# Scan preparation of the Mamba directions: products of du split between GpSimd and VectorE, all four logs in PSUM

## The diff under test

VectorE runs all four `prepare` steps before the first `complete`. GpSimd makes the products of chunks 0 and 1, VectorE those of chunks 2 and 3 after the four completions. All four logs are written over z in PSUM, that of chunk 3 too, which went to SBUF. TensorE turns chunk 2 before chunk 3. ScalarE reads the turned chunks 0, 1 and 2, after the decays; VectorE reads chunk 3. The copy of the last rows moves behind the first |z| and exponential.

```diff
@@ -1927,32 +1927,30 @@
                         dh, c, z = chunk(n)
                         dve.wait_ge(held, n + 1)
                         dve.wait_ge(ln_made, n + 1)
-                        v.tensor_tensor(DT[:, dh, c], DT[:, dh, c] if n == 3 else z, U[:, dh, c],
+                        v.tensor_tensor(DT[:, dh, c], z, U[:, dh, c],
                                         ALU.add).then_inc(sp_made, 1)
+
+                    def product(n):
+                        dh, c, z = chunk(n)
+                        dve.wait_ge(sp_made, n + 1)
+                        v.tensor_tensor(DU[:, dh, c], DT[:, dh, c], XC[:, dh, c], ALU.mult).then_inc(du_made[n], 1)
 
                     prepare(0)
                     prepare(1)
                     prepare(2)
-                    complete(0)
                     prepare(3)
-                    complete(1)
-                    complete(2)
-                    complete(3)
-                    dve.wait_ge(sp_made, 4)
-                    v.tensor_tensor(DU[:, 0, W2:2 * W2], DT[:, 0, W2:2 * W2], XC[:, 0, W2:2 * W2],
-                                    ALU.mult).then_inc(du_made[3], 1)
-
-                    def read_du(turned, dh, m, banks):
-                        dve.wait_ge(du_turned, turned)
-                        return v.tensor_scalar(DUT[:, dh, 8 * m:8 * (m + 1), :],
-                                               banks.rearrange("p g (t c) -> p (g t) c", c=P), 1.0, None, ALU.mult)
-
-                    read_du(1, 1, 0, low[:, 0:2, :]).then_inc(first_read, 1)
+                    for n in range(4):
+                        complete(n)
+                    product(2)
+                    product(3)
+
                     dve.wait_ge(b_turned, 1)
                     dve.wait_ge(x_stored, 16)
                     mask_b(v, R, BT, own, 0)
                     mask_b(v, R, BT, own, 1)
-                    read_du(3, 0, 1, low[:, 0:2, :])
+                    dve.wait_ge(du_turned, 4)
+                    v.tensor_scalar(DUT[:, 0, 8:16, :], low[:, 0:2, :].rearrange("p g (t c) -> p (g t) c", c=P),
+                                    1.0, None, ALU.mult)
 
                 @block.gpsimd
                 def _(pool):
@@ -1961,7 +1959,7 @@
                     for g in range(GROUPS):
                         u = by_sequence(U[:, 0, g * GROUP:(g + 1) * GROUP])
                         nc.gpsimd.memset(u[:, :, rim], 0.0).then_inc(rim_made, 1)
-                    for n in range(3):
+                    for n in range(2):
                         dh, c = 1 - n // 2, slice(n % 2 * W2, (n % 2 + 1) * W2)
                         pool.wait_ge(sp_made, n + 1)
                         nc.gpsimd.tensor_tensor(DU[:, dh, c], DT[:, dh, c], XC[:, dh, c],
@@ -2018,10 +2016,10 @@
                     mm.then_inc(b_turned, 1)
                     pe.wait_ge(sp_made, 3)
                     turn_du(1, pp[0][:, 0:2, :])
+                    pe.wait_ge(sp_made, 4)
+                    turn_du(2, pp[0][:, 2:4, :])
                     pe.wait_ge(first_read, 1)
                     turn_du(3, low[:, 0:2, :])
-                    pe.wait_ge(sp_made, 4)
-                    turn_du(2, pp[0][:, 2:4, :])
 
                 @block.scalar
                 def _(act):
@@ -2049,7 +2047,6 @@
                         if g:
                             copy_rows(g - 1)
                     a.activation(AN[:, :, :], AN[:, :, :], ACT.Exp).then_inc(a_made, 1)
-                    copy_rows(GROUPS - 1)
 
                     for n in range(4):
                         dh, m = 1 - n // 2, n % 2
@@ -2059,24 +2056,27 @@
                         a.activation(DU[:, dh, c], z, ACT.Abs).then_inc(abs_made, 1)
                         act.wait_ge(abs_made, n + 1)
                         a.activation(DU[:, dh, c], DU[:, dh, c], ACT.Exp, scale=-1.0).then_inc(e_made, 1)
+                        if n == 0:
+                            copy_rows(GROUPS - 1)
                     for n in range(4):
                         dh, m = 1 - n // 2, n % 2
                         c = slice(m * W2, (m + 1) * W2)
                         act.wait_ge(e_made, n + 1)
-                        if n < 3:
-                            act.wait_ge(held, n + 1)
-                        a.activation(DT[:, dh, c] if n == 3 else pp[dh][:, 2 * m:2 * m + 2, :].rearrange("p g n -> p (g n)"),
+                        act.wait_ge(held, n + 1)
+                        a.activation(pp[dh][:, 2 * m:2 * m + 2, :].rearrange("p g n -> p (g n)"),
                                      DU[:, dh, c], ACT.Ln, bias=1.0).then_inc(ln_made, 1)
 
                     def read_du(turned, dh, m, banks):
                         act.wait_ge(du_turned, turned)
-                        a.activation(DUT[:, dh, 8 * m:8 * (m + 1), :], banks.rearrange("p g (t c) -> p (g t) c", c=P), ACT.Copy)
+                        return a.activation(DUT[:, dh, 8 * m:8 * (m + 1), :],
+                                            banks.rearrange("p g (t c) -> p (g t) c", c=P), ACT.Copy)
 
                     act.wait_ge(an_made, 1)
                     act.wait_ge(sp_made, 1)
                     scan_decays(a, DA, DT, AN, 0, rest)
+                    read_du(1, 1, 0, low[:, 0:2, :]).then_inc(first_read, 1)
                     read_du(2, 1, 1, pp[0][:, 0:2, :])
-                    read_du(4, 0, 0, pp[0][:, 2:4, :])
+                    read_du(3, 0, 0, pp[0][:, 2:4, :])
 
         UNITS = 64
         PAIRS = UNITS // 2
```

## What the kernel has to compute

```python
def selective_scan(u, dt, A, Bm, Cm, Dskip):
    dA = jnp.exp(dt[..., None] * A)
    dBu = (dt * u)[..., None] * Bm[:, :, None, :]
    def step(h, inp):
        dA_t, dBu_t, C_t = inp
        h = dA_t * h + dBu_t
        return (h, jnp.einsum('bdn,bn->bd', h, C_t))
    ...
def _one_dir(x, cw, cb, xpw, dpw, dpb, A_log, Dskip):
    xc = jax.nn.silu(causal_conv1d(x, cw, cb))
    proj = xc @ xpw.T
    dt_r, Bm, Cm = jnp.split(proj, [DT_RANK, DT_RANK + D_STATE], axis=-1)
    dt = jax.nn.softplus(dt_r @ dpw.T + dpb)
    A = -jnp.exp(A_log)
    return selective_scan(xc, dt, A, Bm, Cm, Dskip)
```

## Baseline

| what | value |
|---|---|
| time, median of 3 runs | 3019.13 us (3012.09 to 3020.03) |
| profiled execution, its own time | 3015.68 us |
| span of its trace | 3013.9 us |
| VectorE (DVE) busy | 2201.1 us, 73% |
| TensorE (PE) busy | 2341.8 us, 78% |
| ScalarE (ACT) busy | 1404.8 us, 47% |
| GpSimd (POOL) busy | 1108.8 us, 37% |
| mean granted TensorE clock | 0.889 |

### One profiled run, no edit

One profiled execution on the slowest core, in us unless ns is written; L12 is line 12 of the kernel. 1 busy time (PEld: TensorE's weight loads), 2 busy tenths in 40 slices (PEclk: granted clock), 3 DMA queues, 4 the chain that ended last, 5 costly groups with the idle time before them and its releaser, 6 DMA issues. The chain is left out here.

```text
span 3013.9 us, 33166 instructions
## 1 busy us (share of the span) xinstructions
PE 2341.8 (78%) x11041; PEld 1596.8 (53%) x11043; DVE 2201.1 (73%) x3384; ACT 1404.8 (47%) x2642; POOL 1108.8 (37%) x597
## 2 busy tenths in 40 slices
PE   0677677667777539998789696799996589889599
PEld 0255355345345426665457275577774467633365
DVE  5699798599799755555764856588885668869466
ACT  2665674467567212222433533467774257520232
POOL 2199298069479411111144162100001300036176
PEclk9699799779889859998899898799998789989699
DMA  4122132122112016654000000212110012000021
GB/s 129 65 98 84 44 112 86 38 84 106 64 57 112 30 46 142 141 135 95 18 11 18 0 0 5 80 65 81 65 49 6 22 64 71 15 20 13 26 77 67
DMA packets 50915, 183.97 MB, mean 61 GB/s; under 512 B 11636, under 2 KB 24776, under 8 KB 33736
## 3 DMA queue, kind: packets, MB, share of 16 engines
q1 hardware_dynamic: 50248, 180.98, 19.3%
q0 software_dynamic: 512, 1.05, 0.1%
HBM read 177.55 MB, written 4.46 MB: 60 GB/s over the span
## 5 line engine op out<-in xcount | busy, mean ns | idle before, releaser
L478 ACT ACTIVATE m1x_R<-m1x_ph,m1s_W 128x512 f32<-128x512 f32 x256 | 176.4, 689 | 106.9 <-PE m1x_ph L293 106.1
L517 DVE TENSOR_TENSOR m1x_HS<-m1x_R,m1x_HS 128x512 fp32r<-128x512 f32 x256 | 175.8, 692 | 68.0 <-ACT m1x_HS L485 63.6
L1322 POOL TENSOR_TENSOR t2x_KM<-t2x_KT,t2x_HM 128x2048 f32<-128x2048 f32 x8 | 28.8, 3604 | 432.5 <-ACT t2x_KT L1395 414.3
L1673 POOL TENSOR_TENSOR t3xs_QH<-t3xs_HS,t3xa_Q 128x512 f32<-128x512 f32 x64 | 81.0, 1267 | 286.7 <-DVE t3xs_HS L1657 286.7
L814 DVE TENSOR_TENSOR m0x_T<-m0x_S,m0x_pb 128x512 f32<-128x512 f32 x128 | 88.0, 688 | 130.1 <-PE m0x_pb L293 130.0
L800 ACT ACTIVATE m0x_S<-m0x_pa 128x512 f32<-128x512 f32 x128 | 76.5, 598 | 213.2 <-PE m0x_pa L293 213.2
L2215 POOL TENSOR_TENSOR t0x1bs_HC<-t0x1bs_HS,t0x1b_CB 128x2048 f32<-128x2048 f32 (+1 forms) x33 | 144.7, 4403 | 22.8 <-DVE t0x1bs_HS L2195 22.7
L2215 POOL TENSOR_TENSOR t0x0bs_HC<-t0x0bs_HS,t0x0b_CB 128x2048 f32<-128x2048 f32 (+1 forms) x33 | 144.7, 4405 | 22.6 <-DVE t0x0bs_HS L2195 22.6
L2215 POOL TENSOR_TENSOR t0x0fs_HC<-t0x0fs_HS,t0x0f_CB 128x2048 f32<-128x2048 f32 (+1 forms) x33 | 144.5, 4397 | 22.1 <-DVE t0x0fs_HS L2195 22.0
L2215 POOL TENSOR_TENSOR t0x1fs_HC<-t0x1fs_HS,t0x1f_CB 128x2048 f32<-128x2048 f32 (+1 forms) x33 | 144.6, 4401 | 22.0 <-DVE t0x1fs_HS L2195 21.7
L779 PE MATMUL m0x_acc<-m0x_HF,m0s_W 128*128 128x512 f32 x256 | 131.1, 594 | 4.0 <-DVE m0x_HF L823 4.0
(11 more groups left out here) (941 smaller groups left out, 7376.8 us busy)
## 6 DMA issues: line engine op xcount, KB each, us to landing
m0x_GS<-m_gate_rows SPq DMA_DIRECT2D x64, 512.0 KB, 6.5
t0x0f_CB<-t0x0f_c_rows SPq DMA_DIRECT2D x16, 1024.0 KB, 4.7
t0x0b_CB<-t0x0b_c_rows SPq DMA_DIRECT2D x16, 1024.0 KB, 4.7
t0x1f_CB<-t0x1f_c_rows SPq DMA_DIRECT2D x16, 1024.0 KB, 4.7
t0x1b_CB<-t0x1b_c_rows SPq DMA_DIRECT2D x16, 1024.0 KB, 4.8
m1x_GS<-m_gate_rows SPq DMA_DIRECT2D x16, 1024.0 KB, 4.7
m1s_W<-in_L_w SPq DMA_DIRECT2D x16, 514.0 KB, 3.6
m2x_GS<-m_gate_rows SPq DMA_DIRECT2D x8, 1024.0 KB, 4.8
```

What stands on the lines that cost most here:

```text
L478: a.activation(R[:, s % 4, :], ph[s % 4][:, :], ACT.Relu, bias=W[:, e % RAW, weights.cut + c:weights.cut + c + 1]).then_inc(relu_ready, 1)
L517: v.tensor_tensor(HS[:, s % 4, 1, :], R[:, s % 4, :], HS[:, s % 4, 0, :].bitcast(F32), ALU.subtract).then_inc(low_made, 1)
L1322: nc.gpsimd.tensor_tensor(KM[:, i % 2, :, :], keys, spread(HM[:, :], W), ALU.mult).then_inc(km_made, 1)
L1673: nc.gpsimd.tensor_tensor(QH[:, s % 4, :], HS[:, s % 4, :], Q[:, c], ALU.mult).then_inc(read, 1)
```

## Timing with the edit

The kernel now needs 0.58% less time.

The changed kernel takes 2999.51 us (median of 5 runs, 2994.68 to 3000.93), against 3019.13 us (3012.09 to 3021.07) before. The ratio is 0.9942 with a 95% interval of 0.9928 to 0.9955, which of 3019.13 us is 17.5 us; the two medians differ by 19.6 us.

A forecast was written before the change was run, and what follows sets the result against it. The prediction took VectorE's chain, standing still beside GpSimd products, to bound each direction's preparation. About 3 us in each of four directions, 12 us, less 0.5 us a direction, left 10 us: 3009 us, between 3000 and 3018.

The forecast's parts named there:

- The wait beside GpSimd: VectorE's fourth prepare: run before any GpSimd product, its subtraction saves 2.03 us; prepares end near 339.2 us instead of 342.8.
- The chain behind it: After the prepares: completions end near 343.8 us, VectorE's products near 348, five batches of turns near 352.
- The gain of a block: Each direction's preparation: last read ends at 353.5 us instead of 356.6, about 3 us in each of four directions.
- The moved row copy: Rows copied behind |z| and exponential, about 1.3 us later; TensorE's time steps wait, costing 0.5 us a direction.
- The rival that ended slower: Late time steps make exponentials hold up VectorE by 4 us a direction; kernel near 3025 us, chance 0.07 for slower.

## Looking back

### Why the prediction was right in direction and too small

Times in this section count from time zero of a direction, the start of the small exponential of the decay rates ahead of the first |z|; the block of a direction is all from there to the last read of a turned chunk. A prepare is the three VectorE operations on a chunk, the second of them a subtraction with both inputs in SBUF; a completion is the addition that ends its time steps dt; a turn is a batch of eight 128x128 transposes on TensorE; the first feed is TensorE's first work for the scan.

**The main cause.** While GpSimd makes a product, VectorE's operations with both inputs in SBUF stand still until that product has ended. In the kernel before, this held up the subtraction of the fourth prepare (3.25 us instead of 1.22) and the completion of chunk 3 (2.48 us, and 1.33 us once the first completion is moved). The kernel before with nothing moved but the first completion behind the fourth prepare took 3000.00 us against 3017.04 (ratio 0.9935). With VectorE's order kept and GpSimd merely held back until the fourth prepare had ended, it took 2996.29 us against 3016.23 (0.9927). Both give all that the change gives (0.9942), within their intervals. The words of the change, two products on each engine, name what adds little: the split alone gave a ratio of 0.9978, and undone in the changed kernel it left 0.9944.

**The wait beside GpSimd: right.** The prediction took 2.03 us off the fourth prepare and put the end of the prepares near 339.2 us in the backward direction, 15.8 us after time zero; it came at 15.95 us. That it came so close is in part luck. The shorter subtraction (2.03 us) and the moved completion (1.2 us), taken from the end before at 342.8 us, give 339.6 and not 339.2, which is 16.2 us after time zero, and with nothing moved but the first completion the prepares did end at 16.17 us; the moved row copy then gave 0.2 us in this direction. The Trainium skill, "SBUF — State Buffer", section "Who interferes with whom", says that a VectorE instruction with two SBUF inputs contends with a GpSimd instruction that reads SBUF, and that one with at most one SBUF input does not outside the two-port modes. The trace agrees: beside GpSimd the subtraction with both inputs in SBUF took 3.25 us, and completions with one input in PSUM 1.21 us.

**The chain behind it: right, with help from the clock.** The prediction had the completions end near 343.8 us, VectorE's products near 348 and the turns near 352, counted in the timeline before; from time zero that is 20.4, 24.6 and 28.6 us. They came at 20.5, 24.1 and 28.3 us. Five batches of turns at the 1.97 us that the prediction named would be 9.85 us, not 9; they took 8.74, because they overlap a little and because the clock rose in the last one, which took 1.56 us where the last batch before took 1.91.

**The gain of a block: mis-sized.** The prediction said 3 us for each direction; the blocks became 3.62 to 4.25 us shorter. It took the backward direction of the first layer, whose block was the shortest before (33.20 us), for all four; the other three were 0.2 to 0.6 us longer. It also put the last read's end 0.5 us too late (353.5 us, which is 30.07 us after time zero, against 29.58).

**The moved row copy: wrong.** The prediction took 0.5 us a direction off, because TensorE's time steps come later. They do take 6.84 us instead of 3.59 in the backward direction of the first layer. But VectorE starts its prepares 1.35 us earlier (2.26 us after time zero instead of 3.61), and its waits for the late time steps, the two longest of 0.59 and 0.20 us, use most of that up. With the copy put back in the changed kernel the prepares end at 16.17 us and the blocks take 29.53 to 29.64 us, the same as with the move (29.57 to 29.59).

**TensorE's clock at the end of the block: left out.** Before, TensorE paused 3.48 us until VectorE had freed the PSUM bank that the next turn writes, and the last two turns and the first feed of the scan ran at a granted clock of 0.50, the level of 1.2 GHz. With the change the turns follow each other without that pause, the clock rises in the last turn, and the feed runs at 1.00, the level of 2.4 GHz, in 1.14 us instead of 2.09. That is 0.95 us in each direction that the sum did not have, 3.8 us in all. With the pause all but filled by sixteen spare transposes, whose result is overwritten, and nothing else changed, the kernel before took 3005.05 us against 3017.04 (0.9961), and the last two turns and the feed ran at 1.00. With the split of the products alone the pause shrank to 2.59 us; in the first layer's backward direction the last turns stayed at 0.50, but the feed ran at 1.00, and it took 1.14 us in all four directions. So what TensorE did in that stretch set the clock behind it. The Trainium skill, "TensorE: Matmul & The Clock Gate", section "Part 4: PE-mode transpose", says that transposes do not bring the clock to its full rate. Here the measurement differs and decides: from 343 us on in the kernel with the spare ones TensorE made nothing but transposes until the feed, and in the last of them the granted clock was 1.00 and 8 turns took 1.04 us instead of 1.91.

**The sum.** 4 times 3 us less 4 times 0.5 us gave 10 us and 3009 us. The ratio gives 17.5 us. The mis-sized terms are the block, the cost of the row copy, which was nothing, and the feed, which the sum did not have. In the two profiled executions the blocks gave 15.65 us and the feeds 3.80 us, and 3.2 us were lost in stretches that the change does not touch, for a reason that no run isolates; executions of the changed kernel alone lie up to 6.25 us apart. The median of 2999.51 us lies half a microsecond under the lower bound of 3000 us. The rival that ended slower, late time steps holding up VectorE by 4 us a direction, did not come. The time steps did come late (6.84 us instead of 3.59), but VectorE's earlier start made up for it to within 0.1 us: the last prepares ended at 15.84 to 16.24 us, beside 16.17 with the copy put back.

### What to carry to other kernels

Look in a timeline for the same VectorE operation at two lengths; where the longer one overlaps a GpSimd instruction and has both inputs in SBUF, move either engine so that they do not meet. One wait on GpSimd, which starts it later, was worth as much here as the whole rearrangement (a ratio of 0.9927 beside 0.9942). Where a wait is removed or shortened ahead of TensorE work, look at the granted clock of that work too: it can gain as well. Here, in the backward direction of the first layer, moving the first completion behind the fourth prepare took 3.2 us off VectorE's chain and gave another 1.6 us in the last turns and the feed.

### What the runs showed that was not expected

Filling an idle stretch of TensorE with useless transposes made the kernel faster: 16 of them in each of four directions gave 0.9961 (0.9947 to 0.9975), since the next two batches of eight took about 1.0 us each instead of 1.9, and the feed 1.14 us instead of 2.09. A VectorE operation that waits gets in between two GpSimd products in a row: in the changed kernel with three products on GpSimd, these took 7.99 us with VectorE's product let in between the second and the third (2.41 us with its wait), while the changed kernel's two, with none between them, took 4.68 us.
